# Layer 1: the third inverse root is refined on VectorE, and GpSimd masks 28 sets

### What is the reference?

```python
def layer1(z):                      # z: x normalized per channel
    h = layernorm(z, norm_in_w, norm_in_b)          # over the 32 channels
    p = einsum('bijd,ed->bije', h, wp)              # 64 channels
    g = sigmoid(einsum('bijd,ed->bije', h, wg))
    ab = p * g * mask[..., None]
    a, b = split(ab, 2, axis=-1)
    t = einsum('bikd,bjkd->bijd', a, b)
    out = layernorm(t, norm_out_w, norm_out_b) @ w_out.T
    return out * sigmoid(h @ w_gate.T)
x = x + layer1(channel_normalized(x))
```

### Which lines change?

In layer 1 VectorE runs the whole inverse root of the third chunk, with the operands of set 7 between its two iterations, and tells GpSimd when it is done; GpSimd then only scales groups 5 to 7. GpSimd masks 28 sets (seven groups of four), and VectorE masks the last four sets only, 28 to 31. In layers 0 and 3 the work stays where it was.

```diff
-MASKED_SETS = 26
+MASKED_SETS = 28
...
             def triangle(n):
                 s = S[n]
-                for k, (first, end) in enumerate(CHUNKS[2:], 1):
+                first, end = CHUNKS[2]
+                if n == 1:
+                    pool.wait_ge(s["rstd_kept"], 1)
+                else:
                     at = slice(first * RPG, end * RPG)
                     y, v, w = rstd[:, at], var[:, at], newton[:, at]
-                    pool.wait_ge(s["guess_ready"], k)
+                    pool.wait_ge(s["guess_ready"], 1)
                     link(pool.tensor_tensor(w, v, y, ALU.mult))
...
                     link(pool.tensor_tensor(y, w, y, ALU.mult))
-                    pool.sem_inc(s["rstd_ready"], 1)
-                    for g in POOL_SCALED[n]:
-                        if first <= g < end:
-                            scale_group(pool, g).then_inc(s["scaled_pool"], 1)
+                for g in range(first, end):
+                    scale_group(pool, g).then_inc(s["scaled_pool"], 1)
...
                     link(dve.tensor_scalar(var[:, at], sums[:, at], 1.0 / CH, EPS, ALU.mult, ALU.add))
-                    if k < 2:
+                    if k < 2 or n == 1:
                         rsqrt(rstd[:, at], var[:, at], newton[:, at], between)
                     else:
                         rsqrt_guess(rstd[:, at], var[:, at]).then_inc(s["guess_ready"], 1)
...
                 operands(6)
-                position_norm(2)
-                operands(7)
+                if n == 1:
+                    position_norm(2, lambda: operands(7))
+                    dve.sem_inc(s["rstd_kept"], 1)
+                else:
+                    position_norm(2)
+                    operands(7)
```

More of the change, by code:

```diff
@@ L276, in build @@
             S[n] |= {k: sem(f"{k}{n}") for k in (
-                "normed", "normed_scalar", "centred", "squared", "guess_ready", "rstd_ready", "scaled", "scaled_pool",
+                "normed", "normed_scalar", "centred", "squared", "guess_ready", "rstd_kept", "rstd_ready", "scaled", "scaled_pool",
                 "z_turned", "z_kept", "z_kept_vector", "projected", "gated", "operands",
```

### What did one profiled run look like?

One profiled execution on the slowest core, in us unless ns is written; L12 is line 12 of the kernel. 1 busy time (PEld: TensorE's weight loads), 2 busy tenths in 40 slices (PEclk: granted clock), 3 DMA queues, 4 the chain that ended last, 5 costly groups with the idle time before them and its releaser, 6 DMA issues.

```text
span 294.2 us, 5298 instructions
## 1 busy us (share of the span) xinstructions
PE 251.3 (85%) x1737; PEld 188.8 (64%) x1737; DVE 217.1 (74%) x558; ACT 168.3 (57%) x323; POOL 143.4 (49%) x168
## 2 busy tenths in 40 slices
PE   8698799999878888998989779988879889999840
PEld 7586355798767854555977769734469545588730
DVE  0787965569997899556899964359988985549992
ACT  3578678686333776874832452454559767876300
POOL 0400088344596001995839930499910037034595
PEclk9999999999999999999999999999988999999995
DMA  7500000000000000000000000000000000000015
GB/s 249 227 2 2 0 2 0 2 0 0 3 1 2 0 0 2 0 0 3 1 0 2 0 2 0 0 2 1 0 0 2 0 1 2 0 2 2 2 71 214
DMA packets 2760, 5.92 MB, mean 20 GB/s; under 512 B 304, under 2 KB 432, under 8 KB 2736
## 3 DMA queue, kind: packets, MB, share of 16 engines
q1 hardware_dynamic: 1872, 3.76, 3.4%
q10 hardware_dynamic: 864, 1.84, 1.7%
HBM read 3.51 MB, written 2.10 MB: 19 GB/s over the span
## 4 chain that ended last, share of the span: by engine, by line
PE 36%; DVE 25%; POOL 17%; issue 11%; ACT 4%; DMA 3%; POOLq 2%; ACTq 1%; DVEq 0%
PE ps L1025 15%; PE ps L1002 7%; POOL ab L423 6%; POOL x L428 4%; PE ps L1018 4%; DVE part_sums L795 3%; DMA x<-x_grid 3%; PE ps L1167 3%; POOL strip_raw L463 2%; DVE stats L665 2%; DVE ab L747 2%; DVE sums L710 2%; DVE ab L751 2%; ACT square L569 2%; POOL centred L305 2%
## 5 line engine op out<-in xcount | busy, mean ns | idle before, releaser
L1025 PE MATMUL ps<-w_folded,square 64*128 64x320 f32 x384 | 65.8, 458 | 8.1 <-issue 3.9
L517 ACT ACTIVATE gates<-ps 128x384 f32<-128x384 f32 x96 | 46.7, 491 | 20.1 <-PE ps L1025 18.4
L751 DVE TENSOR_TENSOR ab<-ps,gates 128x256 f32<-128x256 f32 x90 | 37.8, 423 | 23.4 <-ACT gates L517 19.3
L1025 PEld LDWEIGHTS ps<-w_folded,square 64*128 64x128 f32 x384 | 32.6, 186 | 32.2 <-issue 12.2
L423 POOL TENSOR_TENSOR ab<-gates,rstd x18 | 29.8, 1692 | 18.8 <-DVEq L824 18.8
L370 POOL TENSOR_TENSOR newton<-var,rstd 128x48 f32<-128x48 f32 x3 | 0.9, 285 | 70.0 <-DVE rstd L624 70.0
L1088 PE MATMUL ps<-w_out_folded,strip_raw 128*128 128x128 f32 x192 | 25.7, 279 | 1.1 <-ACT strip_raw L575 1.1
L575 ACT ACTIVATE strip_raw<-ps x24 | 14.0, 597 | 20.0 <-PE ps L1082 20.0
L1002 PEld LDWEIGHTS ps<-params,strip_raw 128*128 128x128 f32 x192 | 22.5, 196 | 3.4 <-DVE strip_raw L704 2.1
L1088 PEld LDWEIGHTS ps<-w_out_folded,strip_raw 128*128 128x128 f32 x192 | 23.3, 192 | 2.0 <-ACT strip_raw L575 1.8
L501 ACT ACTIVATE strip_raw<-ps x24 | 13.8, 596 | 18.9 <-PE ps L948 11.5
(11 more groups left out here) (171 smaller groups left out, 549.8 us busy)
## 6 DMA issues: line engine op xcount, KB each, us to landing
x_new_grid<-x SPq DMA_DIRECT2D x8, 256.0 KB, 2.0
x<-x_grid SPq DMA_DIRECT2D x4, 256.0 KB, 4.8
x<-x_grid ACTq DMA_DIRECT2D x4, 256.0 KB, 6.7
params<-params_dram ACTq DMA_DIRECT2D x1, 713.0 KB, 8.7
params<-params_dram SPq DMA_DIRECT2D x1, 598.5 KB, 7.8
params<-params_dram ACTq DMA_DIRECT2D x1, 64.0 KB, 3.8
```

The costliest lines, as they stand in the source:

```text
L517: act.activation(dst, src[:, 0:GATES, :, :], ACT.Sigmoid).then_inc(s["gated"], 1)
L751: dve.tensor_tensor(dst, lin[:, GATES:PROJ, :, :], gate, ALU.mult).then_inc(s["operands"], 1)
L1025: last = pe.matmul(ps[:, set_bank(t) + b, 0:FOLDED], strip(z_strips, t)[rows, :], w_folded[rows, :], start=True, stop=True)
```

### How fast was the old version?

| what | value |
|---|---|
| median of 3 runs | 295.62 us (295.24 to 296.09) |
| the profiled execution's own time | 296.07 us |
| its span in the profile | 294.2 us |
| granted TensorE clock, mean | 0.982 |
| TensorE busy | 251.3 us (85%) |
| VectorE busy | 217.1 us (74%) |
| ScalarE busy | 168.3 us (57%) |
| GpSimd busy | 143.4 us (49%) |

### What did the forecast say?

The prediction took TensorE to bound layer 1's projections, then VectorE its masked tail. A 0.9 us TensorE loss less 0.6 us from the shorter tail made 0.3 us more: 295.9 us, range 294.9 to 296.8.

### Did it help?

The edit cost 0.51% of the run time.

The changed kernel took 297.12 us (median of four runs, 296.95 to 297.37) against 295.43 us for the kernel before: ratio 1.0051, interval 1.0035 to 1.0067. It is slower, by about 1 to 2 us. On a second chip the same pair stood at 296.94 and 295.62 us: ratio 1.0045 (1.0029 to 1.0062), 1.3 us.

What follows compares the result with a forecast made beforehand.

Steps and rivals of the forecast that it cites:

- TensorE sets the pace, and what it loses ahead of set 12 reaches the end of the layer: Layer 1's projections: TensorE runs sets 10 to 26 without a gap, so all its loss, some 0.9 us, reaches set 28.
- TensorE loses 0.9 us: Layer 1, set 12: VectorE's refinement, about 1.7 us, ends set 9's operands near 119.15 us, delaying TensorE some 0.9 us.
- The masked tail returns 0.6 us: Layer 1's end: VectorE writes 16 masked rows instead of 24, ending at 136.15 instead of 136.76 us, gaining 0.6 us.
- GpSimd's masks bind neither before nor after: Layer 1: GpSimd masks seven groups in 14.3 us, ending near 135.3 us, and does not set the product's start.
- The sum is the layer's: Whole kernel: layer 1's 0.9 us loss less 0.6 us gain makes the time 0.3 us more, 295.9 us.
- the strongest way to a slower end: Layer 1: VectorE's whole 1.7 us reaches TensorE, less 0.6 us, giving 1.1 us more, 296.7 us; chance of slower 0.14.

### Why was the prediction wrong?

The prediction was 295.9 us, no change that matters, with 294.9 to 296.8 us; measured were 297.12 us, and 296.94 us on a second chip. The main cause of the loss is the delay of TensorE by the refinement in VectorE's queue: the refinement alone, with the masks as before, delayed layer 1's product by 1.71 us and took 297.83 us against 295.62. The shorter masked tail gave 0.79 us back, and 0.4 us were lost at the end of the program: 1.71 - 0.79 + 0.4 is 1.3 us, as measured on the second chip. A set is four rows of x, which TensorE projects together; a group is four sets, which are scaled together.

- *TensorE sets the pace, and what it loses ahead of set 12 reaches the end of the layer.* Right. From set 12 on the chain of after has the same steps as before, later by nearly the same amount: set 12 at 119.89 in place of 118.26 us, set 26 at 131.38 in place of 129.70.
- *TensorE loses 0.9 us.* This step failed in size. The mechanism was right: set 12 waits for VectorE's operands of set 9. But counted from the layer's start, which was 0.06 us earlier, TensorE lost 1.69 us, since those operands ended at 119.75 us and not at the forecast 119.15. The refinement itself took what was forecast, about 1.7 us of VectorE. The term left out that its end releases GpSimd's scaling of group 5 just before VectorE scales group 4: VectorE's scaling then took 1.24 us in place of 0.69. With GpSimd made to wait for the end of VectorE's scaling, it took 0.68 us again and the product came 0.54 us sooner. The other 0.25 us or so are a wait of 0.13 us at the refinement's end and 0.14 us from the end of the operands of set 9 to the start of set 12, neither of which the term had.
- *The masked tail returns 0.6 us.* Right in kind, and near in size: 0.79 us between the refinement alone and the whole change. Set 28's masked rows began 2.38 us after the projection of set 26 (131.38 to 133.76 us), where the forecast had 2.6.
- *GpSimd's masks bind neither before nor after.* Right: they ended at 135.80 us, VectorE's last masked row at 137.63 us. With the larger masks alone and the refinement left on GpSimd they would bind: there they ended at 137.71 us and the layer took 0.38 us longer.
- *The sum is the layer's.* This step failed too. The sum ended at layer 1 and took it that the rest of the program keeps its length. The loads of one instruction queue show otherwise: there are ten in either kernel, all ahead of the end before, but in the changed kernel the tenth comes after the output has landed. The tail from GpSimd's last addition to the device time grew from 5.13 to 5.50 us. Fourteen idle waits in GpSimd's program brought the tenth load back ahead of the end, and a tail of 5.06 us; the time was then 1.05 us above the kernel before, with layer 1 at 1.03 us.

The prediction named, as the strongest way to a slower end, that all 1.7 us of VectorE's delay reach TensorE, less 0.6 for the tail, 296.7 us. That is near what layer 1 did (1.7 less 0.8), but the agreement is chance. Before the change the operands of set 9 were done 0.82 us ahead of set 12's start (117.44 and 118.26 us), and that room took up 0.82 us of the refinement's 1.7, as forecast; the longer scaling, the wait and the step to TensorE (0.55, 0.13 and 0.14 us) happened to put as much back. Of the 1.7 us between the medians on the first chip, layer 1 and the program's end explain 1.3 to 1.4; the rest is within the interval.

### What carries over to other kernels?

Work moved to an engine with idle time is free only if that time lies where the work is put: in the kernel before VectorE idled 0.83 us shortly behind the place where the refinement was put, but the operands of set 9, which TensorE waited for, stood in between:

```profile
117.03 0.41 DVE L751 TENSOR_TENSOR ab<-ps,gates 128x256 f32<-128x256 f32 x1
118.27 1.50 DVE L751 TENSOR_TENSOR ab<-ps,gates 128x256 f32<-128x256 f32 x3 [0.83 <-ACT gates L517]
```

When a step is moved, ask also what its end releases and which operation of another engine that starts under; here a single wait on GpSimd returned 0.54 us of layer 1. And in a change of half a per cent look at the end of the program as well: the loads of the instruction queues by stretch, with one stretch behind the span, show whether one falls behind the last output.

### What did the runs show of the hardware that was not expected?

- A VectorE scaling of 128 x 512 elements with two SBUF inputs took 1.24 us in place of 0.69 us when it began 0.35 us into the same operation on GpSimd. It ended 1.6 us after GpSimd's began, and did so too where it began 0.26 us into it (14 idle waits in GpSimd's program, 1.33 us long) and 0.42 us into it (one more wait on VectorE, 1.18 us long): the end was set by GpSimd's operation and not by its own start. GpSimd's first kept its 1.05 us, its second took 1.49 us.
- The length of one engine's program changed the device time behind the last traced work: with the last of ten instruction loads behind the end the tails were 5.42 to 5.57 us, with all ten ahead of it 5.06 to 5.13 us. The Trainium skill, page "Runtime: NRT & Kernel Launch", section "Instruction fetch mechanics", says that programs are fetched in blocks during execution and that crossing a block boundary is mostly hidden. No run here prices a load in the middle of a program; the one behind the end came with about 0.4 us. That this load on queue q14 belongs to GpSimd's program is inferred from the padding and was not seen directly.
- One more wait on GpSimd shifted about 0.4 us from behind the span into it (device time less span 1.84 us, against 2.26 us with one more wait on VectorE), with device times alike, 296.98 and 297.08 us: a span ends where its last recorded instruction does, and kernels are better compared by their device times.
- After 2.12 us without a matmul TensorE's granted clock was 0.76, 0.50, 0.50 and 0.53 in the four windows of 1 us from 138 us on, and the way from the product to the first scaled gates of the layer's end took 1.1 us longer; after 0.95 us at the same place it stayed at 1.00.
